# One-hots of the layer 0 edge stage stored in pairs of tiles

## The diff under test

The bf16 one-hots `sel` and the f32 weighted one-hots `oh` are laid out with two tiles side by side (`[P, tiles / 2, P, 2]`). A new VectorE instruction, `pick`, copies the 32 node numbers of a tile row to bf16 before the step's `weigh`, and has the wait for the edge rows that the first `compare` had. All inputs of `compare` are now bf16, and its innermost dimension is the pair. `weigh` reads a pair of f32 weights in its innermost dimension. TensorE reads `sel` at a step of 4 bytes and `oh` at a step of 8 bytes.

```diff
--- before.py
+++ after.py
@@ -1073,9 +1073,9 @@
     GROUPS_U = U // TURN
     assert NU % R == 0 and NT + 2 * U <= NTX and GROUPS_U == 4
     with es:
-        rows, oh = sb([P, R, U, W]), sb([P, U, P])
-        sel, turned_sel = sb([P, 2, U, P], BF16), sb([P, GROUPS_U, TURN, P], BF16)
-        iota, ident = sb([P, P], BF16), sb([P, P], BF16)
+        rows, oh = sb([P, R, U, W]), sb([P, U // 2, P, 2])
+        sel, turned_sel = sb([P, 2, U // 2, P, 2], BF16), sb([P, GROUPS_U, TURN, P], BF16)
+        iota, ident, locs = sb([P, P, 2], BF16), sb([P, P], BF16), sb([P, 2, U], BF16)
         ab, e1, e2, p = sb([P, 1]), sb([P, 2, U]), sb([P, 2, U]), sb([P, 2, U])
         mx, m1, mrun, mold, negm, fac = sb([P, 1]), sb([1, 1]), sb([1, 1]), sb([P, 1]), sb([P, 1]), sb([P, 2])
         psA = es.enter_context(nc.psum_tensor(fresh("psum"), [P, 2, 3, 512], F32))
@@ -1084,7 +1084,7 @@
         psS = psS_[:, 0:3 * U].rearrange("p (t k) -> p t k", k=3)
         highest, spread_max = psA[0:1, 1, 2, 2 * W:2 * W + P], psA[:, 1, 2, 2 * W + P:2 * W + P + 1]
         (loaded, saved, got0, got1, got2, numbered, hot, turned, evacuated, scored, maxed, max_turned, max_run, max_spread, newmax,
-         weights, weighted, summed, scaled, added, cleared, dve_chain) = (sem() for _ in range(22))
+         weights, weighted, summed, scaled, added, cleared, dve_chain, picked) = (sem() for _ in range(23))
         got = (got0, got1, got2)
         by_tile = stored.rearrange("(p t) c -> p t c", p=P)
         DV = 4
@@ -1153,7 +1153,8 @@
                     pe.wait_ge(hot, 2 * m + (g // 2 + 1))
                     pe.wait_ge(evacuated, 4 * m + g)
                     for t in range(TURN):
-                        last = nc.tensor.transpose(psT[:, t, :], sel[:, k, TURN * g + t, :], ident[:])
+                        at = TURN * g + t
+                        last = nc.tensor.transpose(psT[:, t, :], sel[:, k, at // 2, :, at % 2], ident[:])
                     last.then_inc(turned, 1)
 
                 def score(m, g, blocks):
@@ -1180,7 +1181,7 @@
                     for q in pairs:
                         for k in range(2):
                             t = half * HALF + 2 * q + k
-                            last = nc.tensor.matmul(psA[:, half, q // 3, (q % 3) * W:(q % 3) * W + D + 1], oh[:, t, :], rows[:, s, t, 0:D + 1],
+                            last = nc.tensor.matmul(psA[:, half, q // 3, (q % 3) * W:(q % 3) * W + D + 1], oh[:, t // 2, :, t % 2], rows[:, s, t, 0:D + 1],
                                                     start=(k == 0), stop=(k == 1))
                     if pairs[-1] == PAIRS - 1:
                         last.then_inc(summed, 1)
@@ -1216,13 +1217,19 @@
 
             @block.vector
             def _(dve):
-                def compare(half, k, s, rows_at, weighed=None):
+                by_two = lambda v: v.rearrange("p (a t) -> p a t", t=2).unsqueeze(2)
+
+                def pick(n, k, s, rows_at):
+                    dve.wait_ge(got[s], rows_at)
+                    nc.vector.tensor_copy(locs[:, k, :].unsqueeze(2), rows[:, s, :, W - 2:W - 1]).then_inc(picked, 1)
+
+                def compare(n, half, k, weighed=None):
                     if half == 0:
-                        dve.wait_ge(got[s], rows_at)
+                        dve.wait_ge(picked, n + 1)
                     if weighed is not None:
                         dve.wait_ge(weighted, 2 * weighed + (half + 1))
-                    of = slice(half * HALF, (half + 1) * HALF)
-                    nc.vector.tensor_tensor(sel[:, k, of, :], bc(iota[:].unsqueeze(1), [P, HALF, P]), bc(rows[:, s, of, W - 2:W - 1], [P, HALF, P]),
+                    of = slice(half * PAIRS, (half + 1) * PAIRS)
+                    nc.vector.tensor_tensor(sel[:, k, of], bc(iota[:].unsqueeze(1), [P, PAIRS, P, 2]), bc(by_two(locs[:, k, half * HALF:(half + 1) * HALF]), [P, PAIRS, P, 2]),
                                             ALU.is_equal).then_inc(hot, 1)
 
                 def finalize(n, k, s):
@@ -1253,7 +1260,8 @@
                     dve.wait_ge(weights, n + 1)
                     for half in range(2):
                         of = slice(half * HALF, (half + 1) * HALF)
-                        nc.vector.tensor_tensor(oh[:, of, :], sel[:, k, of, :], bc(p[:, k, of].unsqueeze(2), [P, HALF, P]), ALU.mult).then_inc(weighted, 1)
+                        nc.vector.tensor_tensor(oh[:, half * PAIRS:(half + 1) * PAIRS], sel[:, k, half * PAIRS:(half + 1) * PAIRS],
+                                                bc(by_two(p[:, k, of]), [P, PAIRS, P, 2]), ALU.mult).then_inc(weighted, 1)
 
                 def add(n, first_pair, done):
                     for half in range(2):
@@ -1268,7 +1276,7 @@
 
                 nc.vector.memset(c["idx"][:, NT:NTX], DUMMY)
                 nc.vector.memset(c["loc"][:, NT:NTX], -1.0)
-                nc.vector.tensor_copy(iota[:], c["iota"][:])
+                nc.vector.tensor_copy(iota[:], bc(c["iota"][:].unsqueeze(2), [P, P, 2]))
                 nc.vector.tensor_copy(ident[:], c["ident"][:]).then_inc(numbered, 1)
                 nc.vector.memset(mrun[:], NEG)
                 nc.vector.memset(negm[:], -NEG).then_inc(cleared, 1)
@@ -1276,22 +1284,25 @@
                 dve.wait_ge(loaded, 16)
                 dve.wait_ge(cleared, 1)
                 dve.wait_ge(numbered, 1)
-                compare(0, 0, 0, 32)
-                compare(1, 0, 0, 32)
+                pick(0, 0, 0, 32)
+                pick(1, 1, 1, 32)
+                compare(0, 0, 0)
+                compare(0, 1, 0)
                 finalize(0, 0, 0)
                 raise_max(0)
                 renew(0, again=False)
-                compare(0, 1, 1, 32)
-                compare(1, 1, 1, 32)
+                compare(1, 0, 1)
+                compare(1, 1, 1)
                 finalize(1, 1, 1)
                 with dve.Fori(0, NU // (2 * R)) as i:
                     for u in range(2 * R):
                         n = 2 * R * i + u
                         rows_at = 64 * i + 32 * ((u + 2) // R + 1)
+                        pick(n + 2, u % 2, (u + 2) % R, rows_at)
                         weigh(n, u % 2)
-                        compare(0, u % 2, (u + 2) % R, rows_at, n)
+                        compare(n + 2, 0, u % 2, n)
                         raise_max(n + 1)
-                        compare(1, u % 2, (u + 2) % R, rows_at, n)
+                        compare(n + 2, 1, u % 2, n)
                         renew(n + 1)
                         add(n, i * (4 * R * PAIRS) + 2 * u * PAIRS, i * (4 * R * PAIRS) + 2 * u * PAIRS)
                         finalize(n + 2, u % 2, (u + 2) % R)
```

## The program it belongs to

```python
h = x @ W_w + W_b                                   # 6250 nodes, 128 features
row, col = edge_index                               # 206250 edges
e = leaky_relu(h[row] @ a_src + h[col] @ a_dst + a_b, 0.01)
attention = softmax(e, axis=0)                      # over all edges
out = segment_sum(attention * h[col], row, 6250)
```

## The kernel as it stood

| what | value |
|---|---|
| measured time, median of 3 | 10429.98 us |
| profiled execution, its own time | 10434.35 us |
| span of the profile | 10432.5 us |
| VectorE compare L1225, 2,048 bf16 | x112, median 2287 ns |
| TensorE sum L1183, weight load / matmul record | x3456, median 193 / 276 ns |
| stretch 3400 to 3600 us: PE / DVE / ACT busy | 139.79 / 155.02 / 108.28 us of 200 |
| the same stretch: granted TensorE clock, DMA share | 0.80, 0.41 |
| weight load L2014 in layer 2, bf16 at a step of 4 bytes | x4904, median 97 ns |
| weight load L1163 here, bf16 without a step | x1496, mean 97 ns |

### Profiler output for the unedited kernel

One profiled execution on the slowest core, in us unless ns is written; L12 is line 12 of the kernel. 1 busy time (PEld: TensorE's weight loads), 2 busy tenths in 40 slices (PEclk: granted clock), 3 DMA queues, 4 the chain that ended last, 5 costly groups with the idle time before them and its releaser, 6 DMA issues. The chain is left out here.

```text
span 10432.5 us, 160992 instructions
## 1 busy us (share of the span) xinstructions
PE 6809.6 (65%) x46023; PEld 5893.9 (56%) x46024; DVE 6329.1 (61%) x14526; ACT 2693.5 (26%) x4442; POOL 5209.7 (50%) x5267
## 2 busy tenths in 40 slices
PE   0034433344367674887878873899994888888885
PEld 0033333333266664666666652566663888888885
DVE  8942222222277776666666654777775666666665
ACT  5012222222155553222222222444441000000000
POOL 0047777777600004777777772000002777777773
PEclk6566666666677777999999996999996666666665
DMA  4035554554544444555555563000001333333336
GB/s 165 0 121 156 158 157 155 157 158 154 161 111 112 113 112 117 156 148 155 151 151 155 149 129 88 0 0 0 0 0 47 103 107 103 107 103 105 105 103 86
DMA packets 1150493, 1136.53 MB, mean 109 GB/s; under 512 B 239363, under 2 KB 959825, under 8 KB 1150117
## 3 DMA queue, kind: packets, MB, share of 16 engines
q1 hardware_dynamic: 948422, 666.82, 22.8%
q0 software_dynamic: 195904, 465.66, 16.4%
q10 hardware_dynamic: 6048, 2.84, 0.1%
HBM read 731.30 MB, written 403.51 MB: 109 GB/s over the span
## 5 line engine op out<-in xcount | busy, mean ns | idle before, releaser
L1028 POOL DMA_INDIRECT buf<-node_rows,buf x1728 | 1740.9, 1007 | 527.6 <-issue 526.3
L1522 POOL DMA_INDIRECT buf<-node_rows_ln,buf x1728 | 1713.8, 992 | 562.1 <-issue 490.7
L694 POOL DMA_INDIRECT edge_rows_by_src<-buf x1728 | 1692.0, 979 | 551.1 <-issue 526.2
L1058 PE MATMUL psum<-buf 128*128 128x128 f32 x1728 | 376.6, 376 | 1289.6 <-DVE buf L1021 1289.6
L1058 PEld LDWEIGHTS psum<-buf 128*128 128x128 f32 x1728 | 304.7, 199 | 1310.0 <-issue 1310.0
L2025 PE MATMUL psum<-parts,buf 128*128 x4896 | 917.0, 330 | 98.3 <-DVE buf L2061 49.6
L786 DVE COPY buf<-buf 128x32 int32<-128x32 int32 x108 | 20.1, 186 | 1464.0 <-DMA buf<-records_by_dst 1463.8
L2041 DVE TENSOR_TENSOR buf<-buf,ends_of 128x2048 bf16<-128x2048 bf16 x616 | 727.1, 1222 | 120.7 <-issue 120.7
L2003 ACT CAST buf<-psum 128x1024 bf16<-128x1024 f32 x612 | 619.3, 1012 | 693.7 <-PE psum L2014 693.7
L2406 PE MATMUL psum<-buf 128*128 128x5 f32 x3456 | 744.9, 353 | 49.6 <-ACT buf L2383 49.6
L2406 PEld LDWEIGHTS psum<-buf 128*128 128x128 f32 x3456 | 735.3, 328 | 63.7 <-ACT buf L2383 63.7
(11 more groups left out here) (428 smaller groups left out, 14055.9 us busy)
## 6 DMA issues: line engine op xcount, KB each, us to landing
buf<-edge_rows_by_src SPq DMA_DIRECT2D x114, 1056.0 KB, 5.7
buf<-edge_rows_by_src SPq DMA_DIRECT2D x110, 1024.0 KB
buf<-in_edge_attr SPq DMA_DIRECT2D x864, 128.0 KB
running_weighted_sums<-buf SPq DMA_DIRECT2D x108, 544.0 KB, 3.5
buf<-loc_rows_by_src SPq DMA_DIRECT2D x110, 512.0 KB, 4.9
buf<-loc_rows_by_dst SPq DMA_DIRECT2D x110, 512.0 KB, 4.7
running_sums<-buf SPq DMA_DIRECT2D x108, 512.0 KB, 3.1
edge_rows_by_src<-buf SPq DMA_DIRECT2D x139, 260.0 KB, 2.7
```

Of the source, the lines that this page charges most:

```text
L694: nc.gpsimd.indirect_dma_start(rows, bass.IndirectOffsetOnAxis(ap=at[:, h, t:t + 1], axis=0), st[:, h, t, :], None).then_inc(scattered[h], 16)
L1028: nc.gpsimd.indirect_dma_start(rows[:, t, 0:used], None, table, bass.IndirectOffsetOnAxis(ap=stage[:, t:t + 1], axis=0)).then_inc(sem, 16)
L1058: last = nc.tensor.transpose(psT[:, sg % 2, t * P:(t + 1) * P], oh[:, 4 * sg + t, :], c["ident"][:])
L1522: nc.gpsimd.indirect_dma_start(xn[:, j, t, :], None, table1, bass.IndirectOffsetOnAxis(ap=stage[:, j // 4, at:at + 1], axis=0)).then_inc(g ...
```

## Expected

A cycle of weighing, sums, edge-row load and copy was to bound the step at 19.1 to 19.7 us against about 18.85; 45 steps growing by 0.5 us gave some 23 us, so 10453 us, range 10405 to 10500.

## Measured

The kernel now needs 0.65% more time.

The kernel with the change takes 10494.55 us (median of 8 runs, 10483.02 to 10506.24), against 10429.4 us for the kernel before (8 runs): a ratio of 1.0065, 95% interval 1.0054 to 1.0076. It is slower by about 65 us. The profiled executions have spans of 10483.5 and 10432.5 us.

The account below looks back on a forecast made before the run.

Parts of the forecast that it names:

- shorter compares save VectorE's time and not TensorE's: Compares in all-bf16 pairs take 2.1 us less a step, only on VectorE; TensorE, busy with sums then, keeps its chain.
- VectorE nearly full: In the stage's step of 19.3 us, VectorE and TensorE were said to tie, with VectorE having almost no idle time.
- The cycle: Per step, weighing 2.3, TensorE to last sum 11.4 (10.8 at higher clock), issue 0.1, landing 5.7, copy 0.2: 19.1 to 19.7 us.
- five steps in six grow by about 0.5 us: Steps of the stage without VectorE's 2.9 us pause grow; 45 times 0.5 is some 23 us slower in all.
- The weight loads of TensorE keep their rate: TensorE's weight loads in the stage were expected to run no slower with the new layout.
- slower loads: f32 loads at a step of 8 bytes, 64 a step, running slower would make it far slower than forecast; held unlikely.
- The gain named in the prediction: If rows land in time, TensorE's chain rules: 0.4 us a step, 22 us in all, 10408 us; faster by over 0.2%: 0.24.

## Review

### Why the prediction had the direction right and the size too small

The prediction was 10453 us, slower by 23, in a range of 10405 to 10500; measured were 10494.55 us, slower by 65.

**The main cause of the loss is the place of the wait.** The new copy waits for the edge rows of step n + 2 ahead of the weighing of step n, 4.5 us earlier than the first compare had waited. These rows go into the slot that the sums of step n - 1 free last. So a cycle closes: half the weighing, the sums to the last one, the load, the copy, the next weighing. In the kernel with the change VectorE waited for that load before 47 of its 56 copies, 48.9 us in all, and the stage took 1086.3 us instead of 1026.0. With the wait alone moved there in the kernel before, the stage grew by 38.9 us and the kernel to 10470.08 us (ratio 1.0037, 1.0022 to 1.0051). With everything of the change kept and only the copy moved behind the weighing, the kernel took 10437.09 us (ratio 1.0006, 0.9996 to 1.0016) and the stage 1025.5 us, 60.8 less than with the change. One kernel adds the early wait alone, the other takes the copy and its wait from there and keeps the rest, and both move the time by the larger part of the loss.

**That shorter compares save VectorE's time and not TensorE's was right.** They fell from 2287 to 1224 ns each, 2.1 us a step, and the weighing stayed at 2285 ns, as forecast. TensorE was busy with sums when they ran. With the copy moved behind the weighing and the compares short, the stage took 1025.5 us, where it had taken 1026.0 with the long ones. The forecast also called VectorE nearly full, but before the change it was busy for only 155.02 of 200 us.

**The cycle was right, and of its terms one was clearly too small.** Forecast were 2.3 us of weighing, 11.4 of sums (10.8 in steps with a higher clock), 5.8 for issue and landing, 0.2 for the copy, together 19.1 to 19.7 us against 18.85 before. Measured in steps without VectorE's pause: 2.34, 11.70, 5.87, and 0.10 from the copy's start to the weighing's, with rounding 20.02 us against 18.79 before.

**The step that failed is "five steps in six grow by about 0.5 us".** They grew by 1.23 us, from 18.79 to 20.02; 45 of them make 55 us, and the eight with a pause, each 0.54 us longer, make 4, together nearly the 60.3 us by which the stage grew. Of the 1.23 us, 0.50 lie between the last sum and the next weighing (5.48 to 5.97 us), and that is about what was forecast. The other 0.73 lie in TensorE's time from the first to the last sum, which the forecast took over unchanged from a kernel without the stall. It was 10.98 us on average there, and became 11.70. In a closed cycle that time is paid in full.

About 0.36 us of it is TensorE's clock: in the kernel with only the wait moved, which has the old layout, the sums took 11.33 us, and their first half 6.08 instead of 5.72, because more of it ran at 1.2 GHz: 21.2 of the 31 spacings between its records were the wide ones of that clock (214 ns and not 112), instead of 17.7. With the change it took 6.25 us on average and up to 6.7, with 22.4 wide spacings. TensorE sat idle for 2.8 us before the sums of one step, where it had 1.9 before the change, and the granted clock from 3400 to 3600 us fell from 0.80 to 0.76. That the early wait brings this is shown by the kernel with the wait alone; that it does so through the idle time is likely but not shown, as the same half also grew in a kernel without the stall (below).

**"The weight loads of TensorE keep their rate" missed by little.** In the f32 sums, 16 records take 2.13 us to the end of their matmuls where they took 2.03, about 6 ns each at the higher clock; at the lower one their spacing stayed at 214 ns. That is 0.20 us in the second half of a step's sums (4.77 against 4.57 us). Storing the weighted one-hots tile by tile again, with the copy left early, took 10.4 us off the stage of one execution (10484.12 us for the kernel). The forecast had named slower loads as what would make the kernel far slower; they came, and are the small part. The Trainium skill, SBUF — State Buffer, section "Specifications (TRN2)", wants two hits in each 16-byte line for full bandwidth; at a step of 8 bytes f32 has exactly two, so by that rule the loads would keep their rate. The measurement differs for f32 (192 ns at the median without the step, 197 with it) and decides; for bf16 at a step of 4 bytes it agrees, 98 ns at the median with and without.

So the 60.3 us of the stage are, taking the edits away one after the other from the change: 10.4 for the step of 8 bytes, 11.0 for the copy ahead of the weighing and the rest of the layout, 38.9 for the wait. The copy's own share of the 11.0 is at most 0.10 us a step, some 5 us; the rest is more of the sums at the lower clock (11.51 against 11.33 us), and what brings it stays open. The parts aren't independent: with the copy behind the weighing, the stage is only 0.6 us longer with the step of 8 bytes than without. The parts come from one profiled execution of each kernel.

**The gain named in the prediction does not come with the rows in time either.** Then TensorE's chain was to give 0.4 us a step, 22 us in all. A kernel with short compares, the copy behind the weighing and the weighted one-hots tile by tile took 10434.31 us (ratio 1.0002, 0.9993 to 1.0012), no gain. The time from the last sum to the next weighing did fall, from 5.48 to 5.03 us, by about what was forecast. But TensorE's first half of the sums, alternating between about 5.6 and 6.7 us, took 6.09 us on average instead of 5.72 and took it back. Two steps in a row had 1.83 and 1.82 us of idle time ahead of it and took 5.62 and 6.74 us, so the idle time just before the sums does not decide it alone. Why the clock rises earlier in one step and later in the next stays open.

### What to carry to other kernels

When a small instruction takes over a wait, look at what stands behind it in program order: here 0.19 us of copying put a 5.7 us load into the loop's cycle and made the kernel 65 us slower. Write that cycle out from the end of the reader that frees the buffer to the next use of the data, and put the wait as late as its user allows. A stall on TensorE's path is to be counted with what TensorE's clock may add: with the wait alone the stage lost 38.9 us, about half as much again as the 25.3 us of idle time put down to the load. Time freed on one engine is worth what it takes off the other's chain, and here TensorE's clock took that back.

### What the runs showed that was not expected

- TensorE loads f32 weights at a step of 8 bytes about 3% slower than without one (197 against 192 ns at the median), and only at the higher clock: the sums' records are 118 instead of 112 ns apart there, and 214 ns in both layouts at the lower. bf16 at a step of 4 bytes is no slower (98 ns both).
- The same 32 f32 sum records, with the same 1.8 us of idle time ahead, took 5.62 us in one step (17 of 31 spacings between records wide, at the lower clock) and 6.74 us in the next (28). With VectorE freed of 2.1 us a step and the rows in time, the average of this half was longer (5.72 to 6.09 us) and the stage hardly shorter (1026.0 to 1024.9 us).
